# Transposes of the probabilities ahead of the projection and MLP pieces in four units of an attention strip

## What was changed

In units 1, 4, 5 and 6 of a strip with a tail, the piece that TensorE did between the scores and the transposes of the probabilities now comes between the transposes and `attend`. The pieces are the output projection (unit 1), two steps of the first MLP product (unit 4), and a quarter of the second MLP product (units 5 and 6). Units 0, 2 and 3 keep their order. The lists of the other engines are unchanged.

```diff
                     score(g, u, i)
                     if i == 0 and tail_end:
                         transpose_xn(g - 2, 2)
-                    if i > 0 and tail:
-                        if i == 1:
-                            project_out(g - 1)
-                        if i == 2:
-                            transpose_xn(g - 1, 1)
-                        if i == 3:
-                            mlp_up(g - 1, 2, 4)
-                        if i == 4:
-                            mlp_up(g - 1, 6, 8)
-                        if i == 5:
-                            mlp_down(g - 1, 1)
-                        if i == 6:
-                            mlp_down(g - 1, 3)
+                    if i == 2 and tail:
+                        transpose_xn(g - 1, 1)
+                    if i == 3 and tail:
+                        mlp_up(g - 1, 2, 4)
                     if i > 0:
                         transpose_probs(g, u, i - 1)
                     elif tail:
                         transpose_probs(g - 1, 1 - u, NWIN - 1)
+                    if i == 1 and tail:
+                        project_out(g - 1)
                     if i == 2 and tail:
                         mlp_up(g - 1, 0, 1)
                     if i == 3 and tail:
                         mlp_up(g - 1, 4, 5)
+                    if i == 4 and tail:
+                        mlp_up(g - 1, 6, 8)
+                    if i == 5 and tail:
+                        mlp_down(g - 1, 1)
+                    if i == 6 and tail:
+                        mlp_down(g - 1, 3)
                     if i == 0 and tail_end:
                         project_in(g - 2)
                     if i > 0:
                         attend(g, u, i - 1)
```

## The program it belongs to

```python
aw = jnp.einsum('npmqd,npmkd->npmqk', q_h * SCALE, k_sel)
aw = jax.nn.softmax(aw, axis=-1)
out = jnp.einsum('npmqk,npmkd->npmqd', aw, v_sel)
...
out = out + lepe                       # lepe: 5x5 depthwise convolution of v
x = x + (out @ wo_w + wo_b)
h = _layernorm(x, ln2_g, ln2_b)
h = jax.nn.gelu(h @ mlp_w1 + mlp_b1, approximate=False) @ mlp_w2 + mlp_b2
return x + h
```

## The kernel as it stood

| what | value |
|---|---|
| time, median of 3 runs (lowest to highest) | 25044.88 us (25042.19 to 25059.74) |
| profiled execution: its time, its span | 25044.08 us, 25042.3 us |
| granted TensorE clock over the span | 0.933 |
| 3000 to 4000 us (attention): PE, DVE, ACT busy | 755.59, 670.98, 399.24 us |
| the same stretch: granted clock, DMA share | 0.87, 0.29 |

### One profiled run, no edit

How to read it: one execution, slowest core, us unless ns; L and a number is a source line. 1 busy time by engine, 2 the same in 40 slices (tenths; PEclk the granted TensorE clock), 3 DMA queues, 4 the chain that set the end, 5 groups by cost and what they waited for, 6 DMA issues and landing times. The chain is left out here.

```text
span 25042.3 us, 562231 instructions
## 1 busy us (share of the span) xinstructions
PE 20929.7 (84%) x141828; PEld 10594.3 (42%) x141828; DVE 19911.2 (80%) x24115; ACT 17085.7 (68%) x48102; POOL 9754.7 (39%) x22607
## 2 busy tenths in 40 slices
PE   8777777776688888888888888888888888888877
PEld 5455555554233333333333333333333333333444
DVE  4566666665599998999998989899999999999733
ACT  3343443443688888888888888888888888888521
POOL 0000000001455555555555555555555555555311
PEclk9888888888899999999999999999999999999988
DMA  4322222222222222222222222222222222222233
GB/s 149 108 74 72 73 73 72 73 73 63 54 51 51 51 51 51 51 52 50 51 51 50 51 50 51 50 52 51 52 52 51 52 51 52 51 51 45 56 106 100
DMA packets 4264333, 1545.17 MB, mean 62 GB/s; under 512 B 3422705, under 2 KB 4064882, under 8 KB 4260995
## 3 DMA queue, kind: packets, MB, share of 16 engines
q1 hardware_dynamic: 4260995, 1507.12, 27.3%
HBM read 996.62 MB, written 509.55 MB: 60 GB/s over the span
## 5 line engine op out<-in xcount | busy, mean ns | idle before, releaser
L1560 DVE TENSOR_TENSOR_SCAN s_hs<-s_dA,s_wB_ps 128x480 f32<-128x480 f32 x14336 | 15341.6, 1134 | 1589.9 <-ACT s_wB_ps L1747 1389.4
L1757 ACT ACTIVATE s_dA<-s_dt_ps,s_A_sb 128x224 f32<-128x224 f32 x28672 | 10583.1, 473 | 643.0 <-DVE s_hs L1560 616.6
L1621 PE MATMUL s_wB_ps<-s_x_diag,s_b_rows 126*128 126x224 bf16 x28672 | 7142.6, 396 | 471.5 <-DVE s_hs L1560 411.4
L1634 PE MATMUL s_dt_ps<-s_dt_rows,s_pick 72*128 72x448 bf16 x14336 | 4761.5, 382 | 1605.0 <-ACT s_dA L1757 1540.0
L1409 POOL TENSOR_TENSOR s_own<-s_fan,s_mask 128x224 f32<-128x224 f32 x3584 | 2244.8, 626 | 6668.9 <-ACT s_fan L1769 6658.0
L1621 PEld LDWEIGHTS s_wB_ps<-s_x_diag,s_b_rows 126*128 126x128 bf16 x28672 | 2751.4, 115 | 4527.7 <-DVE s_hs L1560 2673.4
L1647 PE MATMUL s_fan_ps<-s_hs,s_c_cols 128*32 128x224 f32 x57344 | 3792.3, 381 | 2.7 <-DVE s_hs L1560 2.7
L1634 PEld LDWEIGHTS s_dt_ps<-s_dt_rows,s_pick 72*128 72x128 bf16 x14336 | 1786.3, 125 | 3995.8 <-ACT s_dA L1757 3483.4
L1747 ACT ACTIVATE s_wB_ps<-s_hs 128x64 f32<-128x64 f32 x5376 | 1625.3, 302 | 1530.9 <-PE s_wB_ps L1621 1519.3
L1647 PEld LDWEIGHTS s_fan_ps<-s_hs,s_c_cols 128*32 128x32 f32 x57344 | 1736.9, 111 | 1352.7 <-issue 816.7
L942 ACT ACTIVATE b_probs<-b_scores,b_neg_max 128x256 f32<-128x256 f32 x1568 | 720.7, 472 | 2045.9 <-DVE b_neg_max L699 2045.9
(11 more groups left out here) (194 smaller groups left out, 20965.5 us busy)
## 6 DMA issues: line engine op xcount, KB each, us to landing
s_x_diag<-XR SPq DMA_DIRECT2D x6272, 36.0 KB
s_x_halo<-XI SPq DMA_DIRECT2D x672, 224.0 KB, 3.9
b_k_sel<-KT SPq DMA_DIRECT2D x1568, 64.0 KB, 1.9
b_v_sel<-VN SPq DMA_DIRECT2D x1568, 64.0 KB, 2.2
DTR<-s_dts SPq DMA_DIRECT2D x1344, 56.0 KB
XR<-s_xs SPq DMA_DIRECT2D x2352, 32.0 KB, 1.9
s_dt_rows<-DTR SPq DMA_DIRECT2D x896, 84.0 KB
Y<-s_y_sb SPq DMA_DIRECT2D x896, 64.0 KB, 2.2
```

What stands on the lines that cost most here:

```text
L1560: nc.vector.tensor_tensor_scan(hs[:, j % RING, i, :, :].rearrange("p d t -> p (d t)"), dA[u % 2][:, st, HP * half + i, :, :].rearrange("p ...
L1621: last = nc.tensor.matmul(by_time[:, 1 + TAU * g:1 + TAU * g + TAU, :], b_rows[v][:, (NG * st + g) * PAIRS_B + p, :], x_diag[u % 2][:, :, ...
L1634: nc.tensor.matmul(dt_ps[:, f % 2, 0:T].rearrange("p (d n) -> p d n", d=2), pick[:, 2 * f // QD, :], dt_rows[v][:, d:d + 2, :], start=True ...
L1757: step = nc.scalar.activation(dA[u % 2][:, :, :, d, 1:SL].rearrange("n s p t -> n p s t"), dt_ps[:, f % 2, i * T // 2:(i + 1) * T // 2].re ...
```

## Forecast, written ahead of the run

TensorE was taken to lead in units 4 to 6, waiting only for ScalarE's copy. 2.34 us a strip over 55 strips gives 129 us; leaning slightly beyond for the clock, 24,905 us was predicted, range 24,820 to 24,970 us.

## Timing with the edit

Change in run time: -0.63%.

The changed kernel takes 24905.92 us, median of 6 runs (24882.3 to 24950.61), beside 25054.75 us for the kernel before, also 6 runs (25042.19 to 25103.07). The ratio is 0.9937 with a 95% interval of 0.9925 to 0.9949, or 149 us less. The profiled execution has a span of 24903.9 us, and its granted clock over the span is 0.933, as before.

A forecast was written before the change was run, and what follows sets the result against it.

The forecast's parts named there:

- The sum per unit: Units 4 to 6: copy starts earlier by ScalarE's idle time, 0.48, 0.93 and 0.93 us, 2.34 us a strip.
- the limit: VectorE, some 4 to 5 us idle before each maximum in units 4 to 6, should not come to set the pace.
- Unit 1 gave nothing: Unit 1: VectorE's maximum, then the exponentials set the copy; the 4.18 us wait on TensorE stays, nothing is won.
- the links behind unit 6: After unit 6: attended output, normalisation on VectorE and next strip's transposes follow its attend and move along; no size given.
- a term with two signs: TensorE's clock: with shorter gaps it may fall less often, a slight lean beyond the sum, or fall more often.
- The way to a slower kernel: Moved gaps make TensorE's clock fall once more in each strip: about +30 us, 25,075 us; chance of slower 0.04.

## Looking back

### Why the prediction was right

**The cause.** The kernel became 149 us faster (25054.75 to 24905.92 us) because TensorE, while ScalarE copies the transposed probabilities, now has a piece of the MLP to do in units 4, 5 and 6 of a strip: it no longer waits in units 5 and 6, and half as long in unit 4. Per strip the wait fell from 1.11 to 0.52 us in unit 4, and units 5 and 6 became 1.04 us shorter each (11.50 to 10.46 us from scores to scores in unit 5). These are 2.67 us, 147 us over the 55 strips with a tail. With only units 5 and 6 changed both gained the same 1.04 us, and with only an eighth of their piece behind the transposes 0.43 us each. With the three units changed and unit 1 left alone the kernel took 24923.18 us beside 24932.02 us for the whole change, on the same chip.

**The sum per unit was right and somewhat small.** The prediction said that the gain is less than the whole wait (1.11 us in these units), because ScalarE does the exponentials of the next unit ahead of the copy, and took ScalarE's idle time before the copy as the bound: 0.48 us in unit 4, 0.93 us in units 5 and 6. Measured were 0.59, 1.04 and 1.04 us. The idle time counts from the end of the read of the row sums that follows the last exponential, and the copy, when its input is already there, starts before that end: 0.45 us after the start of the last exponential (3145.11 and 3145.56 us), though that exponential takes 0.48 us and the read of the sums, shown from 3145.47 to 3145.68 us, ends later still. So each term was short by 0.11 us, and the sum was 2.34 instead of 2.67 us a strip. In all three units the copy now follows the exponentials directly. In unit 4 the piece that covers it is 0.45 us shorter than in units 5 and 6 (3.17 and 3.62 us) and ends before the copy does, so 0.52 us of the wait stayed there. VectorE did not become the limit, as was said: it stood idle 4.24 us before its maximum in unit 4 and 4.69 us in unit 5.

**Unit 1 gave nothing, as was said.** It had the longest wait of all, 4.18 us, but with no idle time on ScalarE before the copy. With unit 1 alone changed the kernel took 25064.07 us beside 25047.56 us (ratio 1.0004, 0.9995 to 1.0013), and the wait was 4.19 us. VectorE's maximum of unit 1, and the exponentials behind it, set that copy; and the maximum itself begins only when VectorE is done with 3.61 us of the convolution, so the order on VectorE is what a change would have to touch there (not tried).

**The gain moved along to the next strip.** The prediction expected the links behind unit 6 to follow its earlier attend. From the attend in unit 6 to the scores of the next unit 1 a strip took 19.78 us on average before and 19.71 us after, so nothing was lost there.

**The clock was a term with two signs.** The prediction leaned a little beyond its sum for it. The granted clock of the first quarter of the second MLP product, in two successive strips of the kernel before, is in the windows (stretch, length, busy time and instructions of PE, PEld, DVE, ACT, POOL, then clock, DMA share and GB/s):

```profile
3094.30:3097.80 3.50, 3.50 (x16) 2.91 (x17) 0.16 (x1) 1.22 (x1) 0.00 (x0) 1.00 0.23 56
3186.00:3192.00 6.00, 6.00 (x15) 4.44 (x16) 0.17 (x1) 1.24 (x1) 0.00 (x0) 0.51 0.19 57
```

The same 16 matmuls ran at 2.4 GHz in one strip and at about 1.2 GHz in the next (3.71 and 6.59 us), after nearly the same idle times in the unit ahead of them (0.77, 1.11 and 1.77 us in one, 0.68, 1.11 and 1.78 us in the other). The Trainium skill (TensorE: Matmul & The Clock Gate, Part 1) says that the clock goes between these two rates and that the point where it changes differs from run to run. These rows agree on the two rates, and here the point differs from strip to strip of one run. After the change unit 4 took 0.63 us a strip beyond its length at the full clock, 0.90 us before (its mean less its length in a strip that ran at 2.4 GHz throughout, 12.40 and 12.99 us). That is 0.27 us a strip in these two profiles, and 0.46 us with a second profile of the changed kernel; kernels whose unit 4 is the same differ by more (0.90 to 1.50 us), so it isn't shown that the change won it. The way to a slower kernel that the prediction named, that the clock falls once more in each strip, did not come to pass.

**What was overlooked was given back.** From the attend in unit 1 to the scores of unit 4 a strip took 30.05 us before and 30.59 us after, 0.54 us lost. In part it is a longer wait for the load of `k` before the scores of unit 4, 0.96 and 1.46 us. All four profiles with units 5 and 6 fully changed show 30.59 to 30.67 us here, the other four 29.69 to 30.19 us. In us a strip, the cover, the clock, this loss, the next strip and the stretch from the scores to the attend of unit 1 add up to -2.67 - 0.27 + 0.54 - 0.07 + 0.02, that is -2.45, and the strips became 2.42 us shorter.

**The exact hit is luck.** The predicted 24,905 us, 140 us under the 25044.88 us that were known, came within 1 us of 24905.92 us. The cover was 0.33 us a strip larger than the sum, a loss of 0.54 us was not in it, and the clock's 0.27 us may be scatter; these nearly cancel. And the kernel before now measures 25054.75 us, 10 us more, so that the gain is 149 us and not 140.

**What stays open.** Why that stretch lengthens when units 5 and 6 are changed was not tried by itself. It holds TensorE work at either clock and loads that are issued in a fixed order, and the profiles show both shifting. With units 5 and 6 alone changed the stretch was 0.62 us longer and the strips 1.42 us shorter for 2.08 us of cover, and the kernel was 64 us faster. Nor is it explained that units 5 and 6 alone gave 64 us, unit 4 alone 47 us and unit 1 alone a loss of 16 us, but all together 142 and 149 us; the intervals are wide enough that they may simply add.

### What to carry to other kernels

A wait in the profile is worth not its length but the time by which its last link can start earlier: look at the idle time of the engine that does that link, just before it does it. Work that doesn't depend on the link goes between what feeds it and what needs it, and it covers the link only if it reaches to the link's end: 3.62 us did here, 3.17 us left 0.52 us of wait. Of four places that looked alike two gave nearly all of their wait (1.04 of 1.11 us), one a half (0.59 of 1.11 us), and the one with the longest wait, 4.18 us, nothing.

### What was not expected of the hardware

- In these traces ScalarE starts the copy, when its input is ready, before the read of the sums behind the last exponential has ended: the copy began 0.45 us after the start of an exponential of 0.48 us, and the read is shown to end 0.12 us after the copy began. Idle time counted from the end of that read was short by 0.11 us.
- Kernels that differ only in units 1, 5 or 6 take different times beyond the full-clock length in unit 4, whose own order is the same: 0.90 us a strip before, 1.14 us with units 5 and 6 changed, 1.44 us with unit 1 changed, 1.50 us with the last eighth moved. With unit 4 itself changed it was 0.26 to 0.91 us in four profiles, two of them of the same kernel (0.63 and 0.44 us). With one profile each it stays open how much of this comes from the order of work and how much from run to run. Differences of half a microsecond a strip, some 28 us of the time, should therefore not be put down to a part by itself.
- The four kernels that keep the order of unit 1, and the one before, take 2.86 to 2.95 us from its attend to the scores of unit 2, and the three profiles with the projection behind the transposes 3.19 to 3.45 us. The wait for `k` there is 1.83 to 2.10 us in the first and 2.26 to 2.44 us in the others. The cause is open.
